# A graph-attention layer on eight cores: attention terms per weight chunk, and other work moved between engines

## The diff under test

- `b` is now made for each chunk in its own pass: every pass carries one further weight column for each of its heads (325, 260, 260 and 195 columns in place of 336, 256, 256 and 192). The weight columns `wa` of a chunk are multiplied and summed on VectorE (`sum_wa`), not on GpSimd, and only the weights of chunk 0 are loaded at the start. Tiles 0 and 1 get their `b` from small matmuls ahead of tile 2 (`FIRST_B = 2`). `tops`, the exponentials and the products start anew at each chunk, so the attention of every chunk starts three tiles into the next pass (`LAG = 3`); before, only that of the first did.
- The comparisons of the first three units are spread over pass 0, as their `b` come in, and masks are planned apart from values.
- x is normalised by GpSimd (`tensor_scalar` with two scalars per partition), no longer by ScalarE. GpSimd also scales `adj` to bytes, 12 of 16 pieces during pass 0 and 4 at its end. x, the normalised x and the staged weights lie in other buffers.
- The identity is no longer made by `affine_select`: GpSimd sets a 128x129 tile whose first column is 1, it is stored in DRAM and read back with rows of 128, which puts the ones on the diagonal.
- `W_out` is split in place into free heads of `seq_x`, from two input buffers, and is not stored and loaded again. Six of its eight parts for the first two row tiles are multiplied ahead of the last heads.
- The bias is added by two matmuls of one row for each block of 512 columns. In the output stage ScalarE does the negative part from PSUM and the exponential, VectorE two operations in place of four; the own rows of x are loaded and scaled ahead of it, and the results have a buffer for each tile.

```diff
--- before.py
+++ after.py
@@ -44,8 +44,8 @@
 NP = len(CH)
 H0 = tuple(sum(CH[:c]) for c in range(NP))
 CHUNK = tuple(c for c in range(NP) for _ in range(CH[c]))
-BCOL = CH[0] * DH
-COLS = (BCOL + H,) + tuple(n * DH for n in CH[1:])
+BCOL = tuple(n * DH for n in CH)
+COLS = tuple(n * DC for n in CH)
 Q = NP * T
...
@@ -77,36 +77,46 @@
     at = {}
     for c in range(1, NP):
         first, n = NB * H0[c - 1], NB * CH[c - 1]
-        lag = LAG if c == 1 else 0
         for i in range(n):
-            at[first + i] = c * T + lag + i * (T - lag) // n
+            at[first + i] = c * T + LAG + i * (T - LAG) // n
             items[at[first + i]][1] = first + i
+    items += [[None, None] for _ in range(LAG)]
...
+    compared, masked, made = ([[] for _ in items] for _ in range(3))
+    for u in range(UNITS):
+        h, b = divmod(u, NB)
+        c = CHUNK[h]
+        join = (c + 1) * T
+        known = c * T + BLK * (b + 1)
+        if u < 3:
+            for j in range(BLK):
+                compared[min(known + 1 + j, T)].append((u, j))
+        else:
+            n = T + u - 2 if u <= COMPARE_LEAD else max(at[u - COMPARE_LEAD], known + (b == NB - 1))
+            compared[n] += [(u, j) for j in range(BLK)]
+        masked[at[u - LEAD] if u >= LEAD else T - LEAD + u].append(u)
+        i = u - NB * H0[c]
+        made[at[u - LEAD] if i >= LEAD else join + 1 + i].append(u)
+    return items, at, compared, masked, made
...
+W_AT = {6 + 2 * k: (1, k) for k in range(K)}
+W_AT |= {T + 4 + 2 * k: (2, k) for k in range(K)}
+W_AT |= {2 * T + 4 + 2 * k: (3, k) for k in range(K)}
+W_AT |= {3 * T + n: (4, k) for k, n in enumerate((2, 4, 11, 13, 19, 21, 26, 28))}
+WA_AT = {n + 1: c for n, (c, k) in W_AT.items() if k == K - 1 and c < NP} | {1: 0}
...
+        hidT_f = hidT[:].rearrange("p k x i -> p (k x i)").bitcast(F32)
+        acc_f = acc_sb[:].rearrange("p s h t m d -> p (s h t m d)")
+        x_in = hidT_f[:, 0:X_SLOTS * D].rearrange("p (s d) -> p s d", s=X_SLOTS)
+        xn = (hidT_f[:, X_SLOTS * D:(X_SLOTS + 1) * D], acc_f[:, 0:D])
...
                 def load_w_out(k):
-                    sp.wait_ge(whi_made, K * NP + k)
-                    sp.wait_ge(wlo_made, K * NP + k)
-                    sp.dma_start(wo_in, w_out[k * P:(k + 1) * P, :]).then_inc(w_later, 16)
-
-                def store_w_out(k):
-                    sp.wait_ge(wlo_made, K * NP + k + 1)
-                    sp.dma_start(wo_d[:, k, :], wo_made.rearrange("p x d -> p (x d)")).then_inc(wo_stored, 16)
+                    if k < 2:
+                        sp.wait_ge(wlo_made, K * NP)
+                        sp.wait_ge(wa_made, K * NP)
+                    else:
+                        sp.wait_ge(wlo_made, K * NP + k - 1)
+                    sp.dma_start(wo_in[:, k % 2], w_out[k * P:(k + 1) * P, :]).then_inc(wo_loaded[k % 2], 16)
...
-                        sp.wait_ge(wo_stored, 16 * K)
-                        for k in range(K):
-                            sp.dma_start(wo[:, k].rearrange("p x d -> p (x d)"), wo_d[:, k, :]).then_inc(wo_loaded, 16)
...
-                pool.memset(ident[:], 0.0).then_inc(zeroed, 1)
+                pool.memset(diag, 0.0).then_inc(zeroed, 1)
                 pool.wait_ge(zeroed, 1)
-                pool.affine_select(out=ident[:], in_=ident[:], compare_op=ALU.not_equal, fill=1.0, base=0,
-                                   pattern=[[-1, P]], channel_multiplier=1).then_inc(ident_made, 1)
-                pool.memset(seq_x[:, :, :, DH:DC], 1.0).then_inc(ones_made, 1)
-                pool.wait_ge(a12_loaded, 32)
-                for k in range(K):
-                    pool.wait_ge(w_loaded[k], 16)
-                    pool.wait_ge(w_rest[k], 16)
-                    if k >= WA_SLOTS:
-                        pool.wait_ge(wa_made, k - WA_SLOTS + 1)
-                    pool.tensor_tensor(wa_prod[:, k % WA_SLOTS], w_stage[:, k, :].rearrange("p (h d) -> p h d", h=H),
-                                       a12[:, 1:2, :].to_broadcast([P, H, DH]), ALU.mult).then_inc(wa_prod_made, 1)
-
-                pool.wait_ge(wa_prod_made, K)
-                pool.wait_ge(whi_made, 2 * K)
-                pool.wait_ge(wlo_made, 2 * K)
-                pool.memset(seq_y[:, :, :, DH:DC], 1.0).then_inc(ones_made, 1)
-                pool.wait_ge(top_made, 1)
-                pool.partition_all_reduce(top_all[:], top[:], P, RMAX).then_inc(top_all_made, 1)
+                pool.memset(diag[:, 0:1], 1.0).then_inc(diag_made, 1)
...
+                def make_adj(n):
+                    if n < ADJ_EARLY:
+                        pool.wait_ge(adj_loaded[n % ADJ_SLOTS], 16 * (n // ADJ_SLOTS + 1))
+                        stage = adj_stage[:, n % ADJ_SLOTS]
+                    else:
+                        pool.wait_ge(late_loaded[n - ADJ_EARLY], 16)
+                        stage = adj_late[:, n - ADJ_EARLY]
+                    pool.tensor_scalar(adjT[:, n * ADJ_CHUNK:(n + 1) * ADJ_CHUNK, :], stage, float(EDGE), None, ALU.mult
+                                       ).then_inc(adj_made, 1)
...
+                def norm(t):
+                    pool.wait_ge(shift_made, t + 1)
+                    if t >= XN_SLOTS:
+                        pool.wait_ge(turned, 2 * (t - XN_SLOTS) + 2)
+                    s = t % 2
+                    pool.tensor_scalar(xn[t % XN_SLOTS], x_in[:, t % X_SLOTS], rstd[:, s:s + 1], shift[:, s:s + 1], ALU.mult,
+                                       ALU.add).then_inc(xn_made, 1)
+                norm(0)
+                norm(1)
+                for q in range(T):
+                    if q + 2 < T:
+                        norm(q + 2)
+                    for n in range(ADJ_CHUNKS - 2):
+                        if ADJ_AT[n] + 2 == q:
+                            make_adj(n)
+                for n in range(ADJ_CHUNKS - 2):
+                    if ADJ_AT[n] + 2 >= T:
+                        make_adj(n)
+                top_of_all(0)
+                for n in range(ADJ_CHUNKS - 2, ADJ_CHUNKS):
+                    make_adj(n)
+                for c in range(1, NP - 1):
...
+                pool.tensor_scalar(bias_parts[:, 0, :], bias, W_SCALE, None, ALU.mult).then_inc(bias_hi_made, 1)
+                pool.wait_ge(bias_hi_made, 1)
+                pool.tensor_scalar(bias, bias, W_SCALE, None, ALU.mult).then_inc(bias_scaled, 1)
+                pool.wait_ge(bias_scaled, 1)
+                pool.tensor_tensor(bias_parts[:, 1, :], bias, bias_parts[:, 0, :], ALU.subtract).then_inc(bias_made, 1)
+                scale_own(2)
+                scale_own(3)
+                top_of_all(NP - 1)
+                scale_own(0)
+                scale_own(1)
...
-                def project_b0():
-
-                    pe.wait_ge(y0_taken, 1)
-                    hi, lo = weights(0)
-                    left = hT[:, 0]
-                    for k in range(K):
-                        for part, w in ((0, hi), (0, lo), (1, hi)):
-                            i = pe.matmul(yb[:, 0, BCOL:COLS[0]], left[:, part, k, :], w[:, k, BCOL:COLS[0]],
-                                          start=False, stop=k == K - 1 and part == 1, skip_group_check=True)
+                def project_b():
+                    pe.wait_ge(wa_lo_made, 1)
+                    for t in range(FIRST_B):
+                        for k in range(K):
+                            i = multiply(acc[:, 1 + t, 0:CH[0]], hT[:, t], k, weights(0), BCOL[0], COLS[0])
                     i.then_inc(b0_done, 1)
...
                 def project_out(t, k, halves=range(D // BANK)):
-                    pe.wait_ge(wo_loaded, 16 * K)
+                    pe.wait_ge(wlo_made, K * NP + k + 1)
                     pe.wait_ge(hidT_made, 2 * k + t // 2 + 1)
                     left = hidT[:, k, :, t * P:(t + 1) * P]
                     for n in halves:
-                        w = wo[:, k, :, n * BANK:(n + 1) * BANK]
+                        w = wo[k][:, :, n * BANK:(n + 1) * BANK]
                         o = o_ps[t][:, n, :]
-                        pe.matmul(o, left[:, 0, :], w[:, 0, :], start=k == 0, stop=False)
+                        if k == 0:
+                            pe.wait_ge(bias_made, 1)
+                            pe.wait_ge(ones_row_made, 1)
+                            for x in range(2):
+                                pe.matmul(o, ones_row[:], bias_parts[:, x, n * BANK:(n + 1) * BANK], start=x == 0, stop=False)
+                        pe.matmul(o, left[:, 0, :], w[:, 0, :], start=False, stop=False)
...
-                pe.wait_ge(ident_made, 1)
+                pe.wait_ge(ident_loaded, 16)
                 turn(0, 0)
                 turn(0, 1)
-                for q, u in ITEMS:
+                for n, (q, u) in enumerate(ITEMS):
                     if q is not None:
                         c, t = divmod(q, T)
                         if q + 1 < T:
                             turn(q + 1, 0)
                             turn(q + 1, 1)
```

(153 more changed lines are left out.)

370 lines of the change are left out of this document (158 added, 212 removed).

## The program it belongs to

```python
def _L0_gnn_ref(x, adj, W_seq, a1, a2, W_out, b_out):   # N = 4096, D_IN = 1024, H = 16, DH = 64
    seq = (x @ W_seq).reshape(N, H, DH)
    score1 = jnp.einsum('nhd,d->hn', seq, a1)
    score2 = jnp.einsum('nhd,d->hn', seq, a2)
    scores = score1[:, :, None] + score2[:, None, :]
    scores = jax.nn.leaky_relu(scores, negative_slope=ALPHA)
    scores = scores + (1.0 - adj)[None, :, :] * MASK_VAL
    attn = jax.nn.softmax(scores, axis=-1)
    hidden = jnp.einsum('hij,jhd->ihd', attn, seq).reshape(N, D_IN)
    hidden = hidden @ W_out + b_out
    return jax.nn.elu(hidden)

h = jnp.maximum(_layernorm(x, axis=-1), 0.0)
x = x + _L0_gnn_ref(h, adj, L0_gnn_W_seq, L0_gnn_a1, L0_gnn_a2, L0_gnn_W_out, L0_gnn_b_out)
```

## Where the time went without the edit

| | us |
|---|---|
| time before, median of 3 runs | 767.14 (766.06 to 772.94) |
| the profiled execution | 762.66 |
| span of its slowest core, core 0 | 760.8 |
| spans of the eight cores | 746.1 to 760.8 |
| granted clock of the cores | 0.964 to 0.972 |
| TensorE busy / ScalarE busy / VectorE busy / GpSimd busy, core 0 | 679.7 / 532.1 / 517.4 / 20.8 |

### One profiled run, no edit

The page is one execution under the profiler, slowest core; times in us unless marked ns, Lnnn a source line. Parts: engine busy times, 40 slices in busy tenths (PEclk is TensorE's granted clock), DMA queues, the critical chain, the costliest instruction groups (busy, mean ns, idle before and its releaser), DMA issues.

```text
span 760.8 us, 18736 instructions; the slowest of 8 cores (746.1 to 760.8 us)
## 1 busy us (share of the span) xinstructions
PE 679.7 (89%) x7688; PEld 586.9 (77%) x7688; DVE 517.4 (68%) x979; ACT 532.1 (70%) x922; POOL 20.8 (3%) x17
## 2 busy tenths in 40 slices
PE   2359889899769999999999998899999999699985
PEld 1237666566558999999999997889999999667852
DVE  4868656566269868757777666676786676839528
ACT  4136666567599988888766876777778878969302
POOL 0630000000000000000000000000000000000000
PEclk9769989999989999999999999999999999989998
DMA  7717798889444433333464476674353443800104
GB/s 208 264 56 222 218 294 256 279 297 306 146 142 125 120 105 113 98 113 103 114 188 109 155 199 234 201 224 157 117 169 124 156 152 112 248 16 2 57 0 166
DMA packets 37333, 121.11 MB, mean 159 GB/s; under 512 B 4208, under 2 KB 7280, under 8 KB 37248
## 3 DMA queue, kind: packets, MB, share of 16 engines
q1 hardware_dynamic: 37248, 119.91, 50.5%
HBM read 96.80 MB, written 23.10 MB: 158 GB/s over the span
## 4 chain that ended last, share of the span: by engine, by line
PE 48%; issue 22%; DVE 10%; ACT 9%; DMA 8%; SPq 1%; POOL 1%; POOLq 0%; DVEq 0%; ACTq 0%
PE acc L524 22%; PE yb L442 8%; PE yb L443 8%; PE yb L444 8%; DMA wst<-w_out 7%; ACT m L642 5%; DMA seq_x<-w_out_split 2%; DVE stats L744 2%; DVE wst L781 1%; ACT wst L623 1%; DVE hT L768 1%; POOL m L419 1%; ACT vals L653 1%; SPq L387 1%; DVE seq_y L994 1%
## 5 line engine op out<-in xcount | busy, mean ns | idle before, releaser
L642 ACT ACTIVATE m<-arow,bs 128x512 int8<-128x512 f32 x512 | 319.5, 707 | 0.0
L524 PE MATMUL acc<-vals,m 128*128 128x130 f16 x4096 | 250.2, 220 | 1.3 <-DVE acc_sb L892 1.3
L524 PEld LDWEIGHTS acc<-vals,m 128*128 128x128 fp8e4 x4096 | 244.2, 97 | 4.1 <-issue 1.5
L442 PE MATMUL yb<-wx,hT 128*128 128x336 f16 (+2 forms) x512 | 152.1, 297 | 25.4 <-DVE wx L964 15.3
L443 PE MATMUL yb<-wx,hT 128*128 128x336 f16 (+2 forms) x512 | 152.0, 297 | 0.0
L444 PE MATMUL yb<-wx,hT 128*128 128x336 f16 (+2 forms) x512 | 151.7, 296 | 0.0
L442 PE MATMUL yb<-wy,hT 128*128 128x256 f16 (+1 forms) x512 | 134.0, 262 | 6.9 <-DVE seq_y L803 6.9
L443 PE MATMUL yb<-wy,hT 128*128 128x256 f16 (+1 forms) x512 | 134.0, 262 | 0.0
L444 PE MATMUL yb<-wy,hT 128*128 128x256 f16 (+1 forms) x512 | 133.9, 262 | 0.0
L653 ACT ACTIVATE vals<-prod 128x520 f16<-128x520 f32 x128 | 75.1, 638 | 56.0 <-PE acc L524 47.9
L873 DVE SCALAR_TENSOR_TENSOR vals<-vals,prod 128x520 f16<-128x520 f16 x128 | 83.5, 693 | 3.3 <-ACT vals L653 3.3
(11 more groups left out here) (96 smaller groups left out, 618.8 us busy)
## 6 DMA issues: line engine op xcount, KB each, us to landing
hT<-hT_by_tile SPq DMA_DIRECT2D x96, 512.0 KB, 4.0
m<-x SPq DMA_DIRECT2D x32, 512.0 KB, 5.7
hT_by_tile<-hT SPq DMA_DIRECT2D x32, 512.0 KB, 7.4
vals<-adj SPq DMA_DIRECT2D x16, 512.0 KB, 7.3
arow<-a_by_head SPq DMA_DIRECT2D x16, 256.0 KB, 5.4
wst<-w_out SPq DMA_DIRECT2D x8, 512.0 KB, 7.0
w_out_split<-wst SPq DMA_DIRECT2D x8, 512.0 KB, 3.1
seq_x<-w_out_split SPq DMA_DIRECT2D x8, 512.0 KB, 9.6
```

What stands on the lines that cost most here:

```text
L442: pe.matmul(y, left[:, 0, k, :], hi[:, k, c0:c1], start=k == 0, stop=False)
L524: i = pe.matmul(acc[:, it, m * 2 * DC:(m + 1) * 2 * DC], mask[:, j, it * P:(it + 1) * P], vals[:, u % V_SLOTS, j, m].rearrange("p x d -> p ...
L642: i = act.activation(m1[:, u % M1_SLOTS, j, :].bitcast(I8), arow[:, h % AROW_SLOTS, :], ACT.Sign, bias=bs[:, h, b * BLK + j:b * BLK + j + 1])
```

## Expected

The prediction took TensorE to bound the kernel nearly everywhere; 4 + 13 + 4 + 3 + 3 + 3 - 3.5 (middle passes' added columns) - 4 - 3 = 19.5 us, so 767 becomes about 747 us, between 732 and 765.

## On the chip

Slower: a run takes 3.3% more time than it did.

The change made the kernel slower: 1.033 times the time before (95% interval 1.0235 to 1.0425). In two of the four executions, 815.1 and 859.2 us, the cores of one die ran longer at a lower granted clock, so the times compared are those of the other two, 792.07 and 794.11 us. The profiled one, of 794.11 us, has a span of 792.3 us on its slowest core, against 760.8 us.

The account below looks back on a forecast made before the run.

Parts of the forecast that it names:

- TensorE bounds the kernel and idles most at the start: Whole kernel: TensorE bounds nearly everywhere, so the change wins only where TensorE idles, above all at the start.
- the wait on b: Start, after tile 0: TensorE's 15.3 us wait for the summed weight columns of b shrinks, a gain of 13 us.
- the identity term: Start: the identity comes by about 10 us in place of 14.36, a gain of 4 us.
- Pass 0 gives 4 us, and GpSimd does not pace it: Pass 0, 159.8 us: fewer columns and a freer ScalarE give 4 us; GpSimd needs at most 106 us there.
- The strongest rival of the prediction: Pass 0: GpSimd at 4 us an operation paces it at 176 us; 780 us with poor joins; slower by over 1%: 0.09.
- The poor joins: Part of the case for 780 us: poor joins add to a pass 0 paced by GpSimd; no separate size.
- The join behind pass 0 gains 3 us from earlier comparisons: Join behind pass 0: it loses 6 us of 26 before the change; comparisons made earlier save 3 us.
- Three new joins cost 4 us: Three new joins, set against the gains, together cost 4 us.
- W_out without its round trip: W_out handling: dropping its round trip is credited with a gain of 3 us.
- the output stage: Output stage of 20.4 us: halving its 17.3 us of VectorE work leaves TensorE in front, a gain of 3 us.
- The bias costs 3 us: Bias: 16 added matmuls of 512 columns at 0.22 us each take 3.5 us, of which perhaps 3 show.

## Afterwards

### Why the prediction was wrong

The prediction was 747 us, faster; the kernel took 792 to 794 us. The main cause is that GpSimd was given elementwise work right around its reduction across partitions. Going from one kind to the other costs it 7 to 13 us that no record of an operation shows, and this stood on the path at the join behind pass 0 (from its last tile to the second tile of pass 1), which took 31.6 us in place of 10.6. With only the last four adj pieces (slices of `adj` that are scaled to bytes) moved to ScalarE that join took 14.7 us and the kernel 779.2 us; with one useless reduction of 0.39 us added in the middle of pass 0 that pass got 17.7 us longer.

Pass 3 and the stretch behind it lost another 28.5 us. The largest part found there is the order of the output product. In a kernel whose later chunks used the b of chunk 0, which leaves out part of the computation, interleaving six parts of that product with the last heads again brought the stretch behind pass 3 from 120.1 to 102.7 us.

Point by point:

- *TensorE bounds the kernel and idles most at the start.* Right in kind. Tile 2 was taken at 46.7 us in place of 56.9. The term was 4 us for the identity and 13 for the wait on b, 17 in all; it measured 10.2. The wait on b fell from 15.3 to 2.94 us. But the identity did not come at 10 us but at 17.09, later than the 14.36 us of before: its store took 5.8 us from issue to landing and its read back 10.1 us, while x and the weights were being loaded. So the identity term had the wrong sign (-2.7 in place of +4).
- *Pass 0 gives 4 us, and GpSimd does not pace it.* GpSimd did not pace it, and the pass gave 5.9 us. That the size fits is partly luck: the granted clock was 0.99 there in place of 0.95, which the sum did not have. The operations cost 1.2 and 2.8 us where 2.4 us had been taken for each from a product with two inputs. The strongest rival of the prediction, a GpSimd too slow for pass 0, did not happen: with x normalised on ScalarE again the kernel took 795.5 us. The poor joins that the rival also named did come.
- *The join behind pass 0 gains 3 us from earlier comparisons.* This is the step that failed: it lost 21.0 us. The sum priced the operations on GpSimd and had nothing for the time that GpSimd loses between elementwise work and the reduction, 10.93 us ahead of it and 7.64 us behind it; the reduction stood in it as if free. The profile before held a hint: the identity's select stood behind 13.10 us of "issue" on GpSimd although its memset ended at about 0.9 us, and the reduction came after 121.0 us of waiting, in which such a cost cannot be seen. The Trainium skill (GPSIMD Engine Reference, Instruction dispatch) says that the first call to a freshly loaded kernel of GpSimd pays a load of about 6 us with no visible profile instruction. The traces here agree in kind, but the cost comes back: in the kernel with the added reduction the gaps were 6.72 us ahead of the first reduction and 13.34 us ahead of the second, and 7.02 and 6.87 us behind them, so returning to elementwise work costs as well. The two rows of the kernel before:

```profile
14.03 0.28 POOL L410 TENSOR_SCALAR_AFFINE_SELECT ident<-ident 128x128 f32<-128x128 f32 x1 [13.10 <-issue]
...
206.78 0.40 POOL L427 PARTITION_ALL_REDUCE top_all<-top  x1 [121.03 <-DVE top L824]
```

- *Three new joins cost 4 us.* Too little. With the b of chunk 0 read in place of the later ones, so that nothing waits at the end of a pass, the kernel took 769.2 us against 779.2: 10 us. The passes were also tighter than had been read: of the 15 us of idle time in the 468 us from 232 to 700 us, 7.96 were the wait for `W_out` behind pass 3, and pass 3 itself had none, with TensorE busy for all of its 124.5 us.
- *W_out without its round trip gains 3 us, and the output stage 3 us.* The round trip did cost 7.96 us of TensorE before and is gone. But what replaced it cost more, in two ways that the sum did not have. The split moved from pass 2 into pass 3, which has the fewest columns to project and no idle time on TensorE: with seven of its eight parts cut to 64 of 1024 columns, pass 3 was 4.5 us shorter. And six parts of the product went ahead of the last heads, where they cover the join of the last chunk. With b known early they took 15 us of TensorE, in which ScalarE, with no buffer of values free (there are three), stood still for 18.0 us. It needs 6 us a unit (8 tiles of one head; 4.99 + 1.1), did not catch up, and TensorE waited for it later, 7.8 and 9.0 us. The changed kernel shows the same two waits, 7.68 and 8.71 us. Interleaving took 17.4 us off that stretch; what it would give without the early b was not measured. The output stage itself ended 20.2 us after its last transposed tile (772.11 to 792.3) against 22.0 before (738.82 to 760.8), a gain of 1.8 in place of 3.
- *The bias costs 3 us.* Its 16 matmuls are in the stretch behind pass 3 and were not tried apart. Its preparation on GpSimd also slowed VectorE in pass 3, by 1.9 us in one pair of operations.

What stays open is the rest of pass 3: with b early and most of the split left out, pass 3 still took 134.8 us against 124.5. In the trace 5.5 us of that are TensorE's waits and the rest is busy time at a granted clock of 0.97 against 1.00; the cost of its 3 added columns a matmul and of the bias preparation was not measured apart. The gains by stages of different kernels may also not add up exactly, as the granted clock differed between them (0.89 to 0.98 in the stretch behind pass 3).

### What to carry to other kernels

Before GpSimd gets new work, look at the order of its kinds of operations, not only at their times: keep its reductions away from its elementwise work, or let the change fall where the engine idles anyway. A block of matmuls that covers a wait should not stand where the engine that feeds the next units can only work a few buffers ahead; spread it between the units. A loss at one join can eat a gain of equal size elsewhere, so price each stage by its own rows and ask what each moved piece meets in its new place.

### What the runs showed of the hardware

- GpSimd lost 6.7 to 13.3 us going from an elementwise operation to a reduction across partitions and 6.9 to 10.7 us going back, both shown as idle time of "issue". Where the reduction then waits for its input anyway, the first part hides entirely: with 9.06 us of idle time ahead, 0.14 us passed from the maxima at 190.54 to its start at 190.68. Every reduction that showed a gap stood behind elementwise work; no run has two reductions in a row without idle time between them, and why the gaps differ in length stays open.
- Three operations of GpSimd on one partition and 1024 elements took 2.1 to 3.3 us each, about as long as an adj piece on 128 partitions (2.8 us). Beside them some of VectorE's operations with two SBUF inputs slowed (1.22 to 3.14 us, 0.36 to 1.08 us), while its reads of PSUM kept their 0.15 us. The Trainium skill (GPSIMD Engine Reference, Specifications) says that GpSimd shares its SBUF interfaces with VectorE and names as those that collide the instructions with two SBUF inputs and those in a mode with two ports. This trace agrees in part: a mask operation with two SBUF inputs kept its 1.22 us beside GpSimd's.
